# Pseudo-inverse on a compact state with one block-diagonal operand; residual adds on GpSimd

## What was changed

The state becomes V, compact: for each batch 16 columns of Y = XZ and 16 columns of Z transposed, side by side. Only Y is also spread into a block-diagonal operand (bdY). Y is symmetric, and p(Y) times V is the new V, so a round has three products with bdY stationary and the 32 columns of a compact operand moving (16 columns in the last round). VectorE combines each product with a quarter of V (pVq, scaled by ScalarE), and at the end of a round spreads Y, in the last round Z transposed. The start takes eight products of 16 columns to get X transposed in compact form, one product for the column sums, and eight of 16 columns for the first Y. The residual convolution is cut in two around the scores of a1, VectorE's sums of a1 move between the maxima, and the two additions to T go to GpSimd behind the masking of ql. The part of the diff left out renames semaphores of an earlier stage and adds a 16-column constant.

```diff
@@ -199,15 +203,16 @@
         qT, kT, V, a1, a1T, a3, a3T, res, oT = (ar(2048 * i, 2048) for i in range(9))
         toepb = sb("toepb", HEADS * 384).rearrange("p (h n) -> p h n", h=HEADS)
-        ql_bd, kl_bd, bdXT, bdz, bdzT, w3_bd = (
+        ql_bd, kl_bd, bdXT, bdX, bdY, w3_bd = (
             sb(n, 1024).rearrange("p (b h m) -> p b h m", b=B, h=HEADS)
-            for n in ("ql_bd", "kl_bd", "bdXT", "bdz", "bdzT", "w3_bd"))
+            for n in ("ql_bd", "kl_bd", "bdXT", "bdX", "bdY", "w3_bd"))
+        bdZ = bdX
         res_st = scr.rearrange("p (j n) -> p j n", j=BG * PT)
-        bdy, bdt, w2_bd = (a.rearrange("p (b h m) -> p b h m", b=B, h=HEADS)
-                           for a in (a3[:, 0:1024], a3[:, 1024:2048], kT[:, 0:1024]))
+        w2_bd = kT[:, 0:1024].rearrange("p (b h m) -> p b h m", b=B, h=HEADS)
         ql, kl, XM = (sb(n, P).rearrange("p (b m) -> p b m", b=B) for n in ("ql", "kl", "XM"))
-        eye7, eye15, eye13 = (sb(n, P) for n in ("eye7", "eye15", "eye13"))
+        pU1, pU2, pV, pVq = (a3[:, 256 * i:256 * i + 256].rearrange("p (b m) -> p b m", b=B) for i in range(4))
+        XTc = a3[:, 1024:1024 + P].rearrange("p (b m) -> p b m", b=B)
         xpool = sb("xpool", BG * LM)
         xpool_bd = sb("xpool_bd", P)
@@ -408,6 +413,13 @@
             pool.wait_ge(S["lk_ev"], 1)
             nc.gpsimd.tensor_tensor(ql_bd, expand16(ql), mask8_for(B), ALU.mult).then_inc(S["ql_bd"], 1)
+            pool.wait_ge(S["ct_in"], 1)
+            nc.gpsimd.tensor_tensor(T, T, t0, ALU.add).then_inc(S["t_sum"], 1)
+            pool.wait_ge(S["t_sum"], 1)
+            nc.gpsimd.tensor_tensor(T.rearrange("p (j k) -> p j k", k=C), T.rearrange("p (j k) -> p j k", k=C),
+                                    row_("b_out").unsqueeze(1).to_broadcast([P, 16, C]), ALU.add
+                                    ).then_inc(S["t_sum"], 1)
+
             pool.wait_ge(S["cr_in"], 1)
             nc.gpsimd.partition_all_reduce(small[:, 32:34], small[:, 16:18], P, bass.bass_isa.ReduceOp.max
                                            ).then_inc(S["cr_max"], 1)
...
@@ -633,22 +645,17 @@
             pe.wait_ge(S["x_bd"], 1)
             for b in range(B):
-                last = tr(ps[b // 4][:, (b % 4) * P:(b % 4) * P + P], bdz[:, b, :, :], ident)
+                last = tr(ps[b // 4][:, (b % 4) * P:(b % 4) * P + P], bdX[:, b, :, :], ident)
             last.then_inc(S["xT_mm"], 1)
-            for bi in range(BI):
-                for g in range(BG):
-                    for t in range(PT):
-                        c0 = 512 * bi + g * N + t * P
-                        last = mm(ps[4 + bi][:, (g * PT + t) * P:(g * PT + t + 1) * P], qT[:, c0:c0 + P],
-                                  kl_bd[:, 2 * bi + g, :, :], start=True, stop=True)
-                last.then_inc(S["sim1_mm"], 1)
-
+            mm(ps[4][:, P:2 * P], cst_("mask16"), XM.rearrange("p b m -> p (b m)"), start=True, stop=True)
+            for b in range(B):
+                last = mm(ps[4][:, 16 * b:16 * b + 16], bdX[:, b, :, :], cst_("eye16"), start=True, stop=True)
+            last.then_inc(S["xc_mm"], 1)
             pe.wait_ge(S["late_in"], LATE)
-            pe.wait_ge(S["w3_ev"], 1)
-            pe.wait_ge(S["xT_ev"], 2)
             Vb = V.rearrange("p (b t n) -> p b t n", b=B, t=PT)
-            for t in range(PT):
+
+            def residual(t):
                 for h in range(HEADS):
                     for s in range(PT):
                         col = (1 - t + s) * P
@@ -657,44 +664,48 @@
                     if h % 4 == 3:
                         last.then_inc(S["res_mm"], 1)
+            pe.wait_ge(S["xT_ev"], 2)
+            residual(0)
+            pe.wait_ge(S["xc_ev"], 1)
+            for b in range(B):
+                last = mm(ps[7][:, 16 * b:16 * b + 16], bdXT[:, b, :, :], XTc[:, b, :], start=True, stop=True)
+            last.then_inc(S["y0_mm"], 1)
+            for bi in range(BI):
+                if bi == BI - 1:
+                    pe.wait_ge(S["v_new"], 1)
+                for g in range(BG):
+                    for t in range(PT):
+                        c0 = 512 * bi + g * N + t * P
+                        last = mm(ps[4 + bi][:, (g * PT + t) * P:(g * PT + t + 1) * P], qT[:, c0:c0 + P],
+                                  kl_bd[:, 2 * bi + g, :, :], start=True, stop=True)
+                last.then_inc(S["sim1_mm"], 1)
+            pe.wait_ge(S["w3_ev"], 1)
+            residual(1)
             pe.wait_ge(S["res_ev"], 2)
-            pe.wait_ge(S["a1_sub"], BI)
-
-
-
-
-
-            def product(bank, half, lhs, rhs):
+
+            def product(bank, half, rhs, lo):
                 for j in range(4):
                     b = half * 4 + j
-                    last = mm(ps[bank + half][:, j * P:j * P + P], lhs[:, b, :, :], rhs[:, b, :, :],
+                    last = mm(ps[bank + half][:, 32 * j + lo:32 * j + 32], bdY[:, b, :, :], rhs[:, b, lo:32],
                               start=True, stop=True)
                 last.then_inc(S["pi_mm"], 1)
-            def pinv_step(it, meanwhile, last_one):
+            def pinv_step(it, before_first, before_second, lo):
+                before_first(it)
                 for half in range(2):
-                    pe.wait_ge(S["z_new"], it * 2 + 1 + half)
-                    product(0, half, bdXT, bdz)
-                meanwhile(it)
+                    pe.wait_ge(S["y_bd"], it * 2 + 1 + half)
+                    pe.wait_ge(S["vq"], it * 2 + 1 + half)
+                    product(0, half, pVq, lo)
+                before_second(it)
                 for half in range(2):
-                    pe.wait_ge(S["t_ready"], it * 6 + 1 + half)
-                    pe.wait_ge(S["y_ev"], it * 2 + 1 + half)
-                    product(2, half, bdy, bdt)
+                    pe.wait_ge(S["t_ready"], it * 4 + 1 + half)
+                    product(2, half, pU1, lo)
                 for half in range(2):
-                    pe.wait_ge(S["t_ready"], it * 6 + 3 + half)
-                    product(0, half, bdy, bdt)
-                if not last_one:
-                    for half in range(2):
-                        pe.wait_ge(S["t_ready"], it * 6 + 5 + half)
-                        pe.wait_ge(S["zT_new"], it * 2 + 1 + half)
-                        product(6, half, bdzT, bdt)
-                for half in range(2):
-                    if last_one:
-                        pe.wait_ge(S["t_ready"], it * 6 + 5 + half)
-                        pe.wait_ge(S["zT_new"], it * 2 + 1 + half)
-                    product(2, half, bdt, bdzT)
-
-
+                    pe.wait_ge(S["t_ready"], it * 4 + 3 + half)
+                    product(0, half, pU2, lo)
+
+            def nothing(it):
+                pass
             def turn_residual(it):
                 pe.wait_ge(S["gst"], it + KK * BG)
@@ -712,14 +723,15 @@
                                   ident)
                     last.then_inc(S["a1T_mm"], 1)
-            pinv_step(0, lambda it: pe.wait_ge(S["res_ev"], 4), False)
+            pinv_step(0, nothing, lambda it: pe.wait_ge(S["res_ev"], 4), 0)
+            pe.wait_ge(S["a1_sub"], BI)
             with pe.Fori(1, PINV - 1) as it:
-                pinv_step(it, turn_residual, False)
-            pinv_step(PINV - 1, transpose_a1, True)
-
-            pe.wait_ge(S["zT_new"], 2 * PINV + 2)
+                pinv_step(it, turn_residual, nothing, 0)
+            pinv_step(PINV - 1, transpose_a1, nothing, 16)
+
             for b in range(B):
-                last = mm(ps[b // 4][:, (b % 4) * P:(b % 4) * P + P], bdzT[:, b, :, :], w3_bd[:, b, :, :],
+                pe.wait_ge(S["y_bd"], 2 * PINV + 1 + b // 4)
+                last = mm(ps[b // 4][:, (b % 4) * P:(b % 4) * P + P], bdZ[:, b, :, :], w3_bd[:, b, :, :],
                           start=True, stop=True)
             last.then_inc(S["w2_mm"], 1)
             for bi in range(BI):
...
@@ -1044,6 +1056,8 @@
             act.wait_ge(S["xT_mm"], 1)
             for half in range(2):
                 af(half_of(bdXT, half), ps[half], ACT.Copy).then_inc(S["xT_ev"], 1)
+            act.wait_ge(S["cr_in"], 2)
+            af(pV[:, :, 16:32], XM, ACT.Copy, scale=small[:, 34:35]).then_inc(S["w0_set"], 1)
             rr4 = res.rearrange("p (t b h e) -> p t h b e", t=PT, b=B, h=HEADS)
             def residual(n):
@@ -1051,51 +1065,40 @@
                 af(rr4[:, n // 2, 4 * (n % 2):4 * (n % 2) + 4],
                    ps[n].rearrange("p (h b e) -> p h b e", h=4, b=B), ACT.Copy).then_inc(S["res_ev"], 1)
+            def scale_state(half):
+                h = slice(4 * half, 4 * half + 4)
+                af(pVq[:, h, :], pV[:, h, :], ACT.Copy, scale=0.25).then_inc(S["vq"], 1)
+
+            residual(0)
+            residual(1)
+            act.wait_ge(S["w0_set"], 1)
+            act.wait_ge(S["v_new"], 1)
+            for half in range(2):
+                scale_state(half)
             for bi in range(BI):
                 act.wait_ge(S["a1_sub"], bi + 1)
```

(168 more changed lines are left out.)

## The computation

```python
def moore_penrose_pinv(x, iters=6):
    abs_x = jnp.abs(x)
    col = abs_x.sum(-1).max()
    row = abs_x.sum(-2).max()
    z = jnp.swapaxes(x, -1, -2) / (col * row)
    I = jnp.eye(x.shape[-1])
    for _ in range(iters):
        xz = x @ z
        z = 0.25 * (z @ (13.0 * I - xz @ (15.0 * I - xz @ (7.0 * I - xz))))
    return z

def _L2_attn_ref(x, ...):              # b=8, h=8, n=256, dh=16, 16 landmarks
    ...                                # layer norm, q, k, v, landmark means q_l, k_l
    a1 = softmax(q @ k_l^T)            # per batch and head: 256 x 16
    a2 = softmax(q_l @ k_l^T)          # 16 x 16
    a3 = softmax(q_l @ k^T)            # 16 x 256
    out = a1 @ moore_penrose_pinv(a2) @ (a3 @ v)
    res = conv_general_dilated(v, res_w, ...)   # 33 taps along the tokens
    out = (out + res).transpose(0, 2, 1, 3).reshape(b, n, h * dh)
    return x + out @ w_out + b_out

t = t + _L2_attn_ref(_ln_t(t), ...)
```

## The kernel as it stood

| what | us |
|---|---|
| median of 3 runs | 427.49 |
| profiled execution, its own time | 425.02 |
| its span | 422.9 |
| TensorE busy | 318.1 (75%) |
| VectorE busy | 212.2 (50%) |
| ScalarE busy | 167.1 (40%) |
| GpSimd busy | 40.7 (10%) |
| products of the pseudo-inverse (L670), first and last start | 170.3 and 234.4 |

### Its profile

One profiled execution on the slowest core, in us unless ns is written; L12 is line 12 of the kernel. 1 busy time (PEld: TensorE's weight loads), 2 busy tenths in 40 slices (PEclk: granted clock), 3 DMA queues, 4 the chain that ended last, 5 costly groups with the idle time before them and its releaser, 6 DMA issues.

```text
span 422.9 us, 6566 instructions
## 1 busy us (share of the span) xinstructions
PE 318.1 (75%) x2078; PEld 230.5 (55%) x2078; DVE 212.2 (50%) x424; ACT 167.1 (40%) x325; POOL 40.7 (10%) x52
## 2 busy tenths in 40 slices
PE   0986999969564999979999835487734796866882
PEld 0564777745222489979999613376621283324630
DVE  3486999730565548564443355421251474126920
ACT  1077677641441464423335133001111366233841
POOL 2402221120000100050000000022100000000001
PEclk9998999997875999989999965558975898688987
DMA  6530000000000000000000000000000000000000
GB/s 202 142 116 29 2 0 0 0 0 0 2 0 1 0 2 0 2 0 2 0 0 1 2 0 0 2 1 0 0 1 17 14 0 0 14 1 13 0 0 26
DMA packets 3907, 6.23 MB, mean 15 GB/s; under 512 B 1166, under 2 KB 3214, under 8 KB 3729
## 3 DMA queue, kind: packets, MB, share of 16 engines
q1 hardware_dynamic: 3758, 5.70, 5.0%
q10 hardware_dynamic: 132, 0.30, 0.3%
HBM read 5.74 MB, written 0.26 MB: 14 GB/s over the span
## 4 chain that ended last, share of the span: by engine, by line
PE 65%; DVE 15%; ACT 7%; issue 5%; DMA 4%; DVEq 1%; SPq 1%; POOL 1%; POOLq 0%
PE ps L670 12%; PE ps L515 8%; PE ps L923 4%; PE ps L524 4%; PE ps L547 2%; PE ps L479 2%; PE ps L816 2%; PE ps L598 2%; DMA w32b<-w 2%; PE ps L886 2%; PE ps L655 2%; DMA recB<-rec_b 1%; PE ps L902 1%; ACT arena L1150 1%; PE ps L580 1%
## 5 line engine op out<-in xcount | busy, mean ns | idle before, releaser
L1266 DVE TENSOR_TENSOR arena<-arena 128x512 f32 x72 | 46.1, 712 | 6.5 <-ACT arena L981 4.5
L988 ACT ACTIVATE arena<-ps 128x512 f32<-128x512 f32 x72 | 37.4, 602 | 16.5 <-PE ps L515 16.5
L1409 DVE SCALAR_TENSOR_TENSOR arena<-ps,eye 128x512 f32<-128x512 f32 x36 | 24.8, 692 | 33.7 <-PE ps L670 33.3
L515 PE MATMUL ps<-cstb,arena 128*128 128x128 f32 x288 | 36.8, 283 | 4.1 <-DVE arena L1266 4.1
L515 PEld LDWEIGHTS ps<-cstb,arena 128*128 128x128 f32 x288 | 32.5, 144 | 11.4 <-DVE arena L1266 11.0
L670 PE MATMUL ps<-arena 128*128 128x128 f32 x192 | 25.1, 291 | 3.1 <-ACT arena L1074 3.1
L670 PEld LDWEIGHTS ps<-arena 128*128 128x128 f32 x192 | 24.0, 203 | 3.9 <-DVE arena L1409 2.5
L923 PE MATMUL ps<-hC,arena 128*128 128x512 f32 x32 | 22.7, 846 | 0.0
L1167 ACT ACTIVATE arena<-ps,w2c 128x512 f32<-128x512 f32 x16 | 11.0, 688 | 24.2 <-PE ps L923 24.2
L524 PE MATMUL ps<-arena 128*32 128x256 f32 x288 | 19.3, 385 | 0.0
L479 PE MATMUL ps<-arena,off_bd 128*72 128x256 f32 x36 | 9.7, 438 | 11.6 <-POOL off_bd L372 11.6
(11 more groups left out here) (367 smaller groups left out, 618.6 us busy)
## 6 DMA issues: line engine op xcount, KB each, us to landing
toepb<-toep SPq DMA_DIRECT2D x1, 1536.0 KB
w32b<-w SPq DMA_DIRECT2D x1, 1225.0 KB
cstb<-cst SPq DMA_DIRECT2D x1, 768.0 KB
recA<-rec_a SPq DMA_DIRECT2D x4, 128.5 KB
cstb<-cst SPq DMA_DIRECT2D x1, 368.0 KB, 6.9
w32b<-w ACTq DMA_DIRECT2D x1, 297.0 KB
w1b<-moe_w SPq DMA_DIRECT2D x1, 264.0 KB
xC<-x SPq DMA_DIRECT2D x1, 256.0 KB, 3.1
```

The costliest lines, as they stand in the source:

```text
L515: last = tr(ps[c % BI][:, (q * PT + t) * P:(q * PT + t + 1) * P], ST[:, c, t, q * 8:q * 8 + 8, :], ident)
L988: af(SQ[:, c].rearrange("p q n -> p (q n)"), ps[c % BI], ACT.Copy).then_inc(S["s_ev"], 1)
L1266: tt_(ST[:, c], hy.unsqueeze(3).to_broadcast([P, PT, 16, 16]), hx.unsqueeze(2).to_broadcast([P, PT, 16, 16]), ALU.mult).then_inc(S["prod"], 1)
L1409: stt(bdt[:, 4 * half:4 * half + 4].rearrange("p b h m -> p b (h m)"), ps[2 * (n % 2) + half].rearrange("p (b m) -> p b m", b=4), k, eye.u ...
```

## Forecast, written ahead of the run

TensorE was taken to set the time where the change acts. The terms -14.7 - 1.6 - 2.4 + 1.9 + 1.5 gave -15.3 us, hence a forecast of 412 us, 404 to 423 in 8 of 10 cases.

## Timing with the edit

The edit cost 2.4% of the run time.

The changed kernel took 438.86 us (median of 10 runs, 431.76 to 443.96) against 426.93 us for the kernel before (10 runs, 420.91 to 432.25). The ratio, like the one of the last experiment, is taken over the runs of each kernel that weren't in a slow state, and so isn't that of the two medians: 1.0238, with a 95% interval of 1.0163 to 1.0313. The changed kernel is slower, by about 10 us; whether by more than 2% the interval leaves open.

What follows compares the result with a forecast made beforehand.

Steps and rivals of the forecast that it cites:

- the price of a product: In the pseudo-inverse rounds: eight 16-column products took 1.93 us, so narrowing saves nothing and three products cost about 5.6 us.
- The rival: In the rounds: narrow columns halve TensorE's granted clock, three products take 11 us, kernel ends near 434 us; chance 0.06.
- a middle round: Pseudo-inverse: three products, 0.4 us of combining and spreading showing, residual turning fitted inside; 6.5 us against 10.1.
- The stall in round 0: TensorE in round 0 waits 1.5 us on VectorE's earlier sums and ScalarE's late eviction of the last residual banks.
- ahead of round 0: Before the rounds: two more groups of eight narrow products, 4.1 us more with the mask product.
- round 0 and the wait in round 1 together: Round 0 saves 3.7 us of products but stalls 1.5; TensorE's 2.37 us wait in round 1 goes: 2.2 + 2.4 less.
- the four middle rounds: Middle rounds of the pseudo-inverse, each 6.5 us against 10.1: together 14.7 us less.
- the last round: Last pseudo-inverse round: keeps its transposes of a1, loses one product, gains a wait at the end; 1.6 us less.
- The additions on GpSimd: Beside VectorE's masking of kl, which took 2.85 us: running there, they were to cost 1.5 us more.

## Afterwards

### Why the prediction was wrong

The forecast was 412 us, 15 us faster; the kernel came out 10 us slower. The main cause: with 32 columns moving in each product, TensorE's granted clock falls from 1.00 to 0.50 in round 0 and stays there through all the rounds, so three products take 10.08 us where five took 9.24. With every column moved twice, and nothing else changed, the clock comes back within round 1, three products of a later round take 5.31 us, and the kernel 405.83 us against 425.43 for the kernel before on the same chip.

- **The step that failed** was the price of a product: eight products with 16 columns took 1.93 us, so three in a round should take 5.6 us. That price was read from one short burst, which ran directly behind products of 512 columns at a clock of 1.00. Short bursts keep it in the new kernel too: its two groups of eight 16-column products ahead of round 0, set between wide products, took 1.86 us each, and the first eight 32-column products of round 0 took 1.87. Rounds made mostly of narrow products, 67 us of them, did not: eight products took 3.36 us (10.08 / 3). The price was right at one clock; the sum took that clock as given, as the rounds before had it (0.97), and the narrow rounds ran at 0.50.
- **The rival was named, and its chance was too small.** A fall of the clock to half, with the kernel near 434 us, was in the prediction as the strongest way to a slower kernel, at 0.06. It came, with 438.86 us; it had put three products at 11 us, and they took 10.08. What should have raised the chance: in the trace of before no run of such narrow products at a clock of 1.00 is longer than that one burst, and the other groups of 16 and 8 columns (L762 and L779, 1.89 and 1.88 us, between 254 and 268 us) have a stationary operand of only 128x32 and stand in a stretch at 0.50, in which TensorE was busy for 8.55 of 14 us, so nothing bore the forecast out for some 40 us of them (six rounds of 6.5 us).
- **Where the 10 us come from.** From the masking of kl to the first product behind the rounds it is 100.97 us instead of 91.22, 9.75 us more: ahead of round 0 3.8 us more, round 0 with the wait behind it 5.9 less, the four middle rounds 8.2 more (each takes 11.95 us instead of 10.13, and the first of them was at the low clock in the kernel before too), the last round 3.7 more. The next two groups of products, still at the low clock at first, take 3.61 + 5.90 us instead of 2.07 + 3.72, 3.7 us more. Together that is 13.5 us between the two profiled executions; the 10 us of the ratio come from many executions.
- **Not the waits.** The changed kernel has a wait of 1.68 us in round 0, and the clock falls right behind it. Without that wait the clock fell all the same, and the kernel took 437.09 us. With the wait kept and 128 columns moving, it held 1.00 behind it. The kernel before waited 2.37 us, had 0.60 on average over the next 4.3 us, and was back at 1.00 behind them.
- **The rest of the sum was about right.** At the full clock a middle round took 6.26 us with 64 columns and 6.25 with 128, forecast 6.5: from 128 to 64 columns nothing is saved, and two products fewer save what was said; with 32 columns no whole round ran at that clock. The stall in round 0 was 1.68 us, forecast 1.5. With 64 columns the whole stretch is 18.4 us shorter than before (72.83 against 91.22), forecast 15.3. By parts, against the kernel before: ahead of round 0 3.8 us more (forecast 4.1), round 0 and the wait in round 1 together 6.1 less (forecast 2.2 + 2.4), the four middle rounds 13.4 less (forecast 14.7, by its own round times 14.5; the first of them began at the low clock), the last round 2.7 less (forecast 1.6, for a wait at its end that was to be new; the kernel before already waited 0.69 us there). So the terms held in the main; one factor, the clock, turned the sum around.
- **One term was wrong for itself.** The additions on GpSimd were to lengthen VectorE's masking of kl by 1.5 us. It took 2.85 us in both kernels; GpSimd's first addition, 2.25 us where its second took 1.09, is the one that stretched.

### What to carry to other kernels

A price for a product is a price at a clock: before cutting the columns that move, look in the trace for a long stretch that is made of products as narrow as the new ones will be, and read its granted clock; a short burst among wide products proves little. Where the stationary operand sets a product's time, extra moving columns are free (5.31 us for three products with 64 columns, 5.36 with 128), so a narrow operand can be moved twice to see at once whether the clock is what one pays. When the profile shows an engine busy without waits and still late, compare one untouched group of instructions in both traces: the turning of the residual, 0.89 us before and 1.87 after, gave the cause away.

### What the runs showed that was not expected

- More work made the kernel faster: the same products with each column moved twice took 405.83 us instead of 438.86 (437.09 on the same chip, without the wait in round 0).
- TensorE was busy for 11.90 of 11.90 us in a round and was granted 0.50 throughout. Its busy time alone doesn't show that it ran at half its clock; the column of the granted clock does.
- With 64 columns the clock does fall behind a wait (0.50 from 180.0 to 185.4 us) and comes back; with 32 columns it hadn't come back after more than 60 us. Where between 32 and 64 columns the change lies, and why it does, no run shows.
- At the full clock the next limit shows. With 128 columns, TensorE waited 3.26 us in round 2 for GpSimd's copy of the residual, which stood behind the four scalings of a1 there (4.55 us).
